# Phase two in pairs of tiles, the residual stored by feature, and the first transposes of the probabilities ahead of the output projection

## The edit

The residual is stored by feature (XS, features in the partitions, one extra column for the shift), so the turns and the shift copies ahead of the projections go; phase one ends with 16 turns into XS and phase three begins with 16 turns back. A pair (two sequences of one position) goes through the chain of inverse lengths, the output projection, the layer norm and the feed-forward at once: a first step (sequence 0) and a second step (sequence 1) differ in what they carry. Work of a pair lies up to three pairs behind its projection. The window copy of the keys goes from VectorE to ScalarE, the last quarter of the normalising product from VectorE to GpSimd, and the bias into the addition of the feed-forward. Keys and queries are turned in instructions of 1024 columns. The transposes of the keys and queries share one bank each. On TensorE the output projection comes after the first transposes of the probabilities.

The diff, cut to the orders of GpSimd, TensorE and VectorE (added lines; `t` is tile a - 3, `m` is a - 2, `w` two pairs back, `f` and `g` three pairs back, `c` one pair back):

```diff
@@ gpsimd
+            def step(a):
+                nxt, m, t = a.lag(-1), a.lag(2), a.lag(3)
+                f, ahead, w = a.back(3), a.back(-1), a.back(2)
...
+                if a.live:
+                    pool.wait_ge(k_turned, a.index + 1)
+                    add_turned(a, 0, k_sum)
+                    pool.wait_ge(k_squared, a.index * 2 + 2)
+                    halve_squares(0, k_halved)
+                if a.seq == 0 and f.live:
                     inverse_deviation(f)
+                if m.live:
+                    pool.wait_ge(norm_ready, m.pair + 1)
...
+                    normalise(m, 0)
+                if a.live:
+                    pool.wait_ge(q_squared, a.index * 2 + 2)
+                    halve_squares(1, q_halved)
                 if t.live:
...
                     nc.gpsimd.tensor_tensor(pn[:, 0:8, :], exponents(0),
                                             er[:, 0:8].unsqueeze(2).to_broadcast([P, 8, KEYS]),
                                             ALU.mult).then_inc(p_ready[0], 1)
+                if m.live:
+                    normalise(m, 1)
+                if nxt.live:
...
+                    nc.gpsimd.tensor_tensor(hi[:, :], whole, one[:, :].to_broadcast([P, P]),
+                                            ALU.mult).then_inc(x_rounded, 1)
+                    pool.wait_ge(x_rounded, nxt.index + 1)
                 if a.live:
+                    pool.wait_ge(q_turned, a.index + 1)
+                    add_turned(a, 1, q_sum)
+                if nxt.live:
+                    nc.gpsimd.tensor_tensor(lo[:, :], whole, hi[:, :].bitcast(F32),
+                                            ALU.subtract).then_inc(x_split, 1)
@@ tensor
                 if a.live:
+
                     pe.wait_ge(x_split, a.index + 1)
...
+                        project(a, j, j).then_inc(k_done, 1)
+                if o.live:
...
+                    values(o, 0)
+                    values(o, 1)
...
+                    scores(t, 0)
+                    pe.wait_ge(tq_out, t.index * 2 + 2)
+                    scores(t, 1)
...
+                        project(v, half, 4 + half).then_inc(v_done, 1)
...
+                if t.live:
+                    probabilities(t, 0)
+                if second_half and w.live:
...
+                        last = nc.tensor.matmul(bank(WO_BANK)[:, 0:TWO], wo[:, h2, :],
+                                                oT[:, h2, :, :].rearrange("p b t -> p (b t)"),
+                                                start=(h2 == 0), stop=(h2 == PAIRS - 1))
                     last.then_inc(wo_done, 1)
...
+                if t.live:
+                    probabilities(t, 1)
@@ vector
+                if t.live:
+                    differences(t, 1)
+                if chained:
+                    link(c, 10)
+                if first_half and f.live:
+                    normalise(f)
+                if chained:
+                    link(c, 11)
+                if t.live:
+                    sums(t, 0)
+                if second_half and g.live:
+                    add_hidden(g)
+                if t.live:
+                    reciprocals(t, 0)
+                    sums(t, 1)
+                if second_half and w.live:
+                    add_attention(w)
+                if t.live:
+                    reciprocals(t, 1)
```

More of the change, by code:

```diff
@@ L321, in _ @@
                 last.then_inc(y_done, 1)
+            for j in range(NB):
+                for i in range(4):
+                    pe.wait_ge(x_normed, 4 * j + i + 1)
+                    last = nc.tensor.transpose(bank(j)[:, i * P:(i + 1) * P], xn[:, 4 * j + i, :], ident[:, :])
+                last.then_inc(x_turned, 1)
         @block.scalar
@@ L597, in phase_two @@
     warm = sb("warm", [P, 1])
[L598 to L609, removed]
+    oT = sb("o_T", [P, PAIRS, 2, P])
+    xm = [sb(f"xm{p}", [P, 2, P + 1]) for p in range(2)]
+    stats = sb("stats2", [P, 2, 6])
+    mv = sb("mv2", [P, 2, 2])
+    rstd = sb("rstd2", [P, 2])
+    vareps = sb("vareps", [P, 2])
+    xn = sb("xn2", [P, 2, DIM])
+    xnT = sb("xnT2", [P, 2 * P])
+    ge = sb("ge", [P, NCH, 2 * P])
+    u = sb("u", [P, NCH, 2 * P])
     init = sem("init")
@@ L655, in phase_two @@
-    u_ready = sem("u_ready")
-    y2_done = sem("y2_done")
[L657 to L674, removed]
-            step(Tile(s // 2, s % 2))
[L676 to L690, removed]
+    xm_halo, xm_ready = sem("xm_halo"), sem("xm_ready")
@@ new lines, in phase_two, with run, both, quad @@
+    S_BANK = 5
+    GATE_BANK, UP_BANK = 4, 7
+    WO_BANK, LAST_BANK, CHAIN_BANK = 4, 4, 4
+    LN_BANK, Y2_BANK = 7, 7
+    TWO = 2 * P
+    def run(engine, step, round_kq=None, round_v=None):
+        def both(pair, par=None):
+            step(Tile(pair, 0, par))
+            step(Tile(pair, 1, par))
+        def quad(pair):
+            both(pair, 0)
+            both(pair + 1, 1)
+        def first_pairs(l):
+            if round_kq is not None:
+                round_kq(l)
+            both(l * POS, 0)
+            if round_v is not None:
+                round_v(l)
+            both(l * POS + 1, 1)
+        step(Tile(-1, 1))
+        first_pairs(0)
+        quad(2)
+        with engine.Fori(2, POS // 2) as n:
+            quad(n * 2)
+        with engine.Fori(1, DEPTH - 1) as l:
+            first_pairs(l)
+            with engine.Fori(1, POS // 2) as n:
+                quad(l * POS + n * 2)
+        first_pairs(DEPTH - 1)
+        with engine.Fori(1, POS // 2 - 1) as n:
+            quad(n * 2 + (DEPTH - 1) * POS)
+        for s in range(TILES - 4, TILES + 6):
+            step(Tile(s // 2, s % 2))
@@ L692, in weights, with so_far @@
+    def so_far(a):
+        return min(a.index, TILES) if isinstance(a.pair, int) else a.index
     def weights(chunk):
@@ L867, in turn, with turn_heads, chunk_columns @@
                 return nc.tensor.transpose(dst, src, ident[:, :])
-            def step(now):
-                nxt, a, t, w, f, g = (now.lag(n) for n in (-1, 0, 1, 2, 3, 4))
+            def turn_heads(t, n, j):
+                for i in range(4):
+                    h = 2 * (4 * j + i)
+                    last = turn(bank(T_BANKS[n])[:, i * P:(i + 1) * P],
+                                kq[t.par][t.seq][:, n, h:h + 2, :].rearrange("p h e -> p (h e)"))
+                return last
+            def chunk_columns(c):
+                return slice((c % 2) * TWO, (c % 2) * TWO + TWO)
@@ new lines, in hidden, with scores @@
+            def hidden(part, c, b, columns):
+                c0, m = CHUNKS[c]
+                return nc.tensor.matmul(bank(b)[0:m, columns],
+                                        w1[:, part * HIDDEN + c0:part * HIDDEN + c0 + m], xnT[:, :],
+                                        start=True, stop=True)
+            def scores(t, half):
+                nc.tensor.matmul(bank(S_BANK + half), ident16[:, :], wide(tile_of(masks, t.pos), 2),
+                                 start=True, stop=False, skip_group_check=True)
+                for quad in (2 * half, 2 * half + 1):
+                    for win in range(WINDOWS):
+                        block_at = (quad % 2) * WINDOWS + (win % 2) * 2 + win // 2
+                        for side in range(2):
+                            h2, rows = 2 * quad + side, 64 * side
+                            last = nc.tensor.matmul(
+                                bank(S_BANK + half)[rows:rows + 64, block_at * KEYS:(block_at + 1) * KEYS],
+                                qbd[:, h2, win].rearrange("p a i -> p (a i)"),
+                                kT[t.seq][:, h2, WIN * win:WIN * win + KEYS],
+                                start=False, stop=(win == WINDOWS - 1), skip_group_check=True,
+                                tile_position=(0, rows))
+                last.then_inc(s_done, 1)
@@ L871, in step @@
+            def step(a):
+                v, t, o = a.lag(2), a.lag(3), a.lag(4)
+                w, f, g = a.back(2), a.back(3), a.back(3)
+                first_half, second_half = a.seq == 0, a.seq == 1
                 if a.live:
                     pe.wait_ge(x_split, a.index + 1)
[L873 to L881 removed]
@@ L899, in step @@
-                if g.live:
+                    pe.wait_ge(w_split, a.layer * W_CHUNKS + 2)
+                    wait(pe, k_squared, a.index * 2)
+                    wait(pe, k_turned, a.index)
+                    wait(pe, v_out, (a.index - 2) * 2)
+                    for j in range(2):
+                        project(a, j, j).then_inc(k_done, 1)
+                if o.live:
+                    pe.wait_ge(v_shifted[o.seq], (o.pair + 1) * 16)
+                    pe.wait_ge(q_squared, so_far(a) * 2)
+                    pe.wait_ge(q_turned, so_far(a))
+                    values(o, 0)
+                    values(o, 1)
@@ new lines, in step @@
+                if first_half and f.live:
+                    pe.wait_ge(xm_ready, f.pair + 1)
+                    wait(pe, x_ready, f.pair + POS)
```

(158 more changed lines are left out.)

961 lines of the change are left out of this document (429 added, 532 removed).

## What the kernel has to compute

```python
x = x + layernorm(gated_linear_attention(layernorm(x)))        # phase one
y = layernorm(x)
for i in range(6):                                             # phase two
    y = attn_layer(shift_tokens(y)) + y
    y = ffn_layer(shift_tokens(y)) + y
x = x + layernorm(y)                                           # phase three

def attn_layer(x, Wqkv, qs, ksc, Wo):          # x (2, 1024, 128), 16 heads of 64
    q, k, v = split(x @ Wqkv)
    q, k = l2norm(q) * qs, l2norm(k) * ksc     # then the rotary turn
    return local_attention(q, k, v) @ Wo       # windows of 32, each sees itself and the one before

def ffn_layer(x, g, bln, W1, b1, W2, b2):      # hidden size 341
    a, gate = split((layernorm(x) * g + bln) @ W1 + b1)
    return a * gelu(gate) @ W2 + b2
```

## Where the time went without the edit

| what | value |
| --- | --- |
| time, median of 3 runs (lowest to highest) | 2054.63 us (2054.05 to 2055.77) |
| the profiled execution's own time, its span | 2055.97 us, 2054.2 us |
| busy: DVE, PE, ACT, POOL | 88%, 86%, 78%, 71% |
| busy in 600 to 700 us: DVE, PE, ACT, POOL | 90.90, 91.10, 87.09, 76.19 us |
| mean of one, POOL: fold of squares, first probabilities, high part, low part | 1266, 1044, 401, 458 ns |
| mean of one, ACT: square of 512 columns | 599 ns |

### Profiler output for the unedited kernel

How to read it: one execution, slowest core, us unless ns; L and a number is a source line. 1 busy time by engine, 2 the same in 40 slices (tenths; PEclk the granted TensorE clock), 3 DMA queues, 4 the chain that set the end, 5 groups by cost and what they waited for, 6 DMA issues and landing times. The chain is left out here.

```text
span 2054.2 us, 59707 instructions
## 1 busy us (share of the span) xinstructions
PE 1772.3 (86%) x20400; PEld 1443.1 (70%) x20400; DVE 1810.5 (88%) x4662; ACT 1603.6 (78%) x3240; POOL 1458.1 (71%) x1400
## 2 busy tenths in 40 slices
PE   6836899989999989999989999989999989999984
PEld 2325777777777777777777777777777767777773
DVE  6977999989999989999999999999999999998984
ACT  4015788888888888888888888888888888888882
POOL 3946777776777776777776777777777777777761
PEclk9967999999999999999999999999999999999996
DMA  5000110111110011110011111011111011110010
GB/s 161 0 1 19 32 30 23 31 61 31 41 29 25 27 61 31 41 31 28 23 61 31 41 31 28 23 61 33 38 31 28 23 61 38 34 31 28 23 30 21
DMA packets 43704, 72.94 MB, mean 36 GB/s; under 512 B 15044, under 2 KB 27730, under 8 KB 43410
## 3 DMA queue, kind: packets, MB, share of 16 engines
q1 hardware_dynamic: 43666, 72.48, 12.4%
HBM read 21.34 MB, written 1.05 MB: 11 GB/s over the span
## 5 line engine op out<-in xcount | busy, mean ns | idle before, releaser
L848 POOL TENSOR_TENSOR kq<-kq,inv 128x512 f32<-128x512 f32 x288 | 338.3, 1201 | 274.1 <-DVE inv L1318 274.1
L1106 ACT ACTIVATE pT<-PS 64x512 f32<-64x512 f32 x384 | 227.3, 592 | 116.2 <-PE PS L867 114.0
L862 PE MATMUL PS<-w_hi,x_hi 128*128 128x512 f32 x576 | 261.2, 454 | 33.0 <-DVE w_lo L1335 24.2
L806 POOL TENSOR_TENSOR kq<-kq,kq_sin 128x1024 f32<-128x1024 f32 x96 | 227.8, 2372 | 78.7 <-DVE kq_sin L1184 78.7
L1045 ACT ACTIVATE sqr<-PS 128x512 f32<-128x512 f32 x384 | 209.0, 599 | 85.8 <-DVE kq_sin L1184 57.8
L1181 DVE TENSOR_TENSOR kq<-PS,turn_tab 128x512 f32<-128x512 f32 x384 | 258.9, 674 | 3.7 <-PE PS L864 3.1
L811 POOL TENSOR_TENSOR sqr<-sqr 128x512 f32<-128x512 f32 x192 | 239.0, 1266 | 0.0
L938 PEld LDWEIGHTS PS<-kT,qbd 128*64 128x64 f32 x6144 | 194.9, 138 | 52.5 <-issue 52.5
L863 PE MATMUL PS<-w_lo,x_hi 128*128 128x512 f32 x576 | 231.3, 402 | 0.0
L864 PE MATMUL PS<-w_hi,x_lo 128*128 128x512 f32 x576 | 231.1, 401 | 0.0
L1058 ACT ACTIVATE qbd<-PS 64x512 f32<-64x512 f32 x384 | 226.4, 590 | 3.2 <-PE PS L867 0.8
(11 more groups left out here) (147 smaller groups left out, 4549.1 us busy)
## 6 DMA issues: line engine op xcount, KB each, us to landing
vs<-vn SPq DMA_DIRECT2D x96, 384.0 KB, 3.3
vs<-vn SPq DMA_DIRECT2D x94, 128.0 KB, 2.3
wkq<-in_Wqkv SPq DMA_DIRECT2D x12, 512.0 KB, 4.9
w_v<-in_Wqkv SPq DMA_DIRECT2D x6, 512.0 KB, 6.5
w_o<-in_Wo SPq DMA_DIRECT2D x6, 512.0 KB, 4.5
w<-in_W SPq DMA_DIRECT2D x6, 341.0 KB, 2.9
X<-in_x SPq DMA_DIRECT2D x2, 512.0 KB, 4.3
ropes<-in_rope SPq DMA_DIRECT2D x1, 1024.0 KB
```

The lines of the kernel that those rows point to most:

```text
L806: nc.gpsimd.tensor_tensor(k, k, kq_sin[:, 0], ALU.add).then_inc(k_sum, 1)
L848: nc.gpsimd.tensor_tensor(part, part, by.unsqueeze(2).to_broadcast([P, 8, DH]), ALU.mult).then_inc(hat, 1)
L862: nc.tensor.matmul(bank(b), hi, w_hi[:, columns], start=True, stop=False)
```

## Expected

Waits in a loop through GpSimd's split were to bound the kernel: 21.3 us a tile, 2.4 more, over 96 tiles 235 us; 30 added for filling and turns, 30 off for faster GpSimd: 2290 us, range 2120 to 2390.

## Measured

Run time went up by 24.9%.

The kernel became slower: 2565.43 us, median of 4 runs (2564.92 to 2567.76), beside 2055.03 us of the kernel before in the same comparison: a ratio of 1.2486, 95% interval [1.2465, 1.2508], or 510 us more.

What follows compares the result with a forecast made beforehand.

Steps and rivals of the forecast that it cites:

- the loop that sets the step: GpSimd's split, last in its step, holds the next key projection: 4.4 us empty plus 14.0 of work, at least 18.4 a tile.
- the last link of the chain of inverse lengths: In a pair's first step GpSimd normalises only after this link, some 13 us after the key projection begins.
- forecast 10.4: In a pair's first step, 10.4 us of GpSimd work follow the chain's last link before the split.
- about 23 us on the first step of a pair: First step: some 13 us to the chain's last link, then 10.4 us of GpSimd work before the split.
- near 20 on the second: Second step: the last probabilities wait for the output projection, whose sixteen matmuls take an estimated 3.4 us; near 20 us.
- with some overlap: Allowance taking the pair's steps of about 23 and near 20 us to 21.3 us a tile, 2.4 more.
- the last probabilities wait there for the output projection: In a pair's second step, sixteen matmuls of twice the columns come first, an estimated 3.4 us.
- 4.4 us: Key projection to turned keys, GpSimd idle: six matmuls about 1.4 us, a square 0.6, two turning products 1.2 each.
- 30 us for filling and the turns outside phase two: Added to the whole run: two more filling steps and the turns outside phase two, some 30 us.
- The 30 us taken off for a faster GpSimd: Taken off the whole run: GpSimd going faster beside a quieter VectorE, 30 us.
- twice 674 ns: Basis for a turning product of 1024 columns: twice the 674 ns of 512, an estimated 1.2 us each.
- its other way: Waits overlap and TensorE alone sets 17.5 us a tile, with 30 of filling 1955 us; faster by over 0.2%: 0.13.

## Afterwards

### Why the prediction was right in its direction and wrong in its size

- The forecast was 2290 us, slower by 235 us; measured were 2565.43 us, slower by 510. That the change would be slower although every engine has less or equal work was right, and for the stated kind of reason: engines that issue in a fixed order wait for one another in a loop.
- The main cause: in the new order two hand-overs hold the next pair of tiles, and with either one alone put right the steady pair still takes 47.8 us, against 37.7 before. One is on TensorE and VectorE: the output projection stands behind the first transposes of the probabilities, and VectorE adds its result ahead of the last probabilities, so that the last transposes come 7.9 us after the first, against 1.8 before. The other is on GpSimd: the split of the next tile's input (into the high and the low part that its key projection waits for) stands last in its queue. With the projection put back ahead the kernel took 2513.87 us, with the split moved to the front 2541.86, with both 2299.61: 51 and 24 us alone, 266 together. That is more than half of the 510.
- The third piece is again a place in a queue: in a pair's first step GpSimd multiplies the first probabilities only behind half of the normalising and a fold of squares. Put ahead of them, with the two other moves, the kernel took 2173.06 us. So three moves that remove no work give back 392 of the 510 us. Of the 118 us that are left, 33 lie ahead of the first pair (its variance addition comes at 257.2 us, that of the first tile came at 224.5) and most of the rest in the pairs (40.1 us on average, 38.0 before, the starts of the layers included); what holds these was not taken apart.
- The forecast said that the split, made last in GpSimd's step and waited for by the next key projection, closes the loop that sets the step. In a pair's first step that went as forecast: the last link of the chain of inverse lengths ended 13.4 us after the key projection began (forecast some 13), and the split 9.8 us after that (forecast 10.4). But it was taken as the only hold. TensorE's last transposes ended at the same time, and opening the loop alone (the split moved to the front) changed the steady pair not at all. Where two chains join at the same time, taking either for the cause predicts a gain that doesn't come.
- The step that failed in the sum is the second step of a pair. The forecast put about 23 us on the first step of a pair, near 20 on the second, and then, "with some overlap", 21.3 a tile. Measured were 23.4 (1005.97 to 1029.34 us) and 24.6 (1029.34 to 1053.91 us). That the last probabilities wait there for the output projection was foreseen, but what it costs was put too low. The projection, 3.4 us by the full clock, took 5.3 behind TensorE's wait, and from its end to the next key projection 2.7 us more went by, for VectorE's addition, the last probabilities and their transposes; the forecast names no term for these. With the projection ahead of the transposes and the split early, the second step took 20.1 us.
- One term of the sum was too small without being the cause. From the start of the key projection to the turned keys the forecast had 4.4 us, and it took 5.05 in a first step and 6.8 in a second (1029.34 to 1036.15): there ScalarE squares the keys behind the GELU of the step before, with a table load of 1.28 us ahead of it (1030.40). In the second step of 20.1 us it took 7.3.
- The clock was left out of the forecast. Before, TensorE's waits were mostly below 1 us and the granted clock 0.97 to 1.00 in the steady stretches; now it waits 4.2 and 2.5 us for the probabilities, and the granted clock is 0.50 and 0.68 in the work behind. That slow work takes time where nothing else holds: with the projection and the split moved, filling the wait of 4.2 us with useless matmuls brought the feed-forward back from 3.62 to 1.89 us and the time from 2299.61 to 2255.22 us. In the kernel as changed, useless matmuls in four such waits brought the full clock too, and the time rose to 2613.56 us, since the split still held the next step and the longer loop stood still each time it began again. So the clock is a part, not the main cause.
- The forecast added 30 us for filling and the turns outside phase two, and the measured loss has 25 outside the steady pairs. The 30 us taken off for a faster GpSimd: normalising did get faster (1203 to 1043 ns), but nothing was gained by it that the runs show. Two smaller points: twice 674 ns is 1.35 us, not the 1.2 that the forecast wrote, though 1.22 was measured; and the 17.5 us a tile of its other way is more than the "below 17.2" that it gives TensorE, and is not worked out.

### What to carry to other kernels

When work is regrouped, don't add up what each engine has to do; follow each instruction that another engine waits for back through the queue of its own engine, and ask what stands ahead of it that nobody waits for yet. Put what is waited for first (here the split and the first probabilities), and work that is ready early (here the output projection) into the waits. When a wait is taken away and the time stays, look for a second one that ends at the same moment before calling the theory wrong: only the two changes together show it.

### What the runs showed of the hardware that was not expected

- Short waits cost TensorE twice. With the output projection put back ahead, TensorE waited 1.6 us for the last probabilities, worked 0.66 us and waited 2.0 us for the split; in the 6.2 us behind that the granted clock was 0.53, and matmuls of 512 columns took 0.63 us there where they take 0.40. The 2.6 us lost so are nearly what the second step had gained (2.7). With the split early as well, the wait of 1.6 us stands alone, and in the 3.7 us behind it the granted clock was 1.00.
- A longer loop body has a price of its own. With 68 matmuls a pair added, or 14, TensorE stood up to 4.0 and 3.9 us ahead of the loop's first matmul with nothing to wait for that the profile shows, ten times in each run, which is how often the loop begins again; the instruction queue moved 209 and 179 packets where the same kernels without them moved 96 and 97, and such waits stayed at 0.4 us. The Trainium skill, "Runtime: NRT & Kernel Launch", in the section on instruction fetch, says that a taken branch to a target that isn't held must first have it fetched. The packets agree with that; no run here isolates it.
- GpSimd's product of 512 columns took 1203 ns before and 1043 ns after, with the same operands. The 1203 is a mean of unlike ones: before, GpSimd ran three in a row, of 1045, 1492 and 1072 ns on average. VectorE ran the last quarter of the same product beside them (1567 ns for one), beginning with the first. It ended some 0.5 us after the first of GpSimd's three, and the second, which begins in that time, is the slow one; no run takes VectorE's product away alone.
